# Expert stages of a transformer block: GpSimd issues gathers and scatters by pairs of tiles, scatters four tiles behind

**Profiler page.** How to read it: one execution, slowest core, us unless ns; L and a number is a source line. 1 busy time by engine, 2 the same in 40 slices (tenths; PEclk the granted TensorE clock), 3 DMA queues, 4 the chain that set the end, 5 groups by cost and what they waited for, 6 DMA issues and landing times. The chain is left out here.

```text
span 1630.2 us, 40326 instructions
## 1 busy us (share of the span) xinstructions
PE 1362.5 (84%) x12202; PEld 749.7 (46%) x12205; DVE 1095.5 (67%) x2445; ACT 867.4 (53%) x1382; POOL 712.4 (44%) x1348
## 2 busy tenths in 40 slices
PE   3669999999998659989476899999999975789981
PEld 2323333433333638778433243333433335578871
DVE  6768998899975762222286789999899947522223
ACT  2427777777767113333243377777777740333333
POOL 6612222323222627777574132332323234477773
PEclk9759999999999559999777699999999985699996
DMA  4943222222234201111369122221222331011126
GB/s 134 318 146 115 67 72 66 68 64 70 72 107 109 76 9 49 50 51 51 92 201 318 59 72 64 70 72 57 77 64 68 89 95 50 19 52 50 50 52 166
DMA packets 146064, 143.87 MB, mean 88 GB/s; under 512 B 21136, under 2 KB 130896, under 8 KB 145744
## 3 DMA queue, kind: packets, MB, share of 16 engines
q1 hardware_dynamic: 134576, 122.71, 24.6%
q0 software_dynamic: 9216, 18.89, 4.1%
q10 hardware_dynamic: 2208, 1.51, 0.3%
HBM read 71.47 MB, written 70.78 MB: 87 GB/s over the span
## 5 line engine op out<-in xcount | busy, mean ns | idle before, releaser
L424 DVE TENSOR_REDUCE ways<-ab_ring 128x2 f32<-128x512 f32 (+2 forms) x558 | 351.6, 685 | 43.4 <-PE ab_ring L373 25.4
L424 DVE TENSOR_REDUCE ways<-aa_ring 128x2 f32<-128x512 f32 (+2 forms) x540 | 340.3, 685 | 51.4 <-PE aa_ring L373 20.6
L897 ACT ACTIVATE ab_prob<-ab_st 128x1024 f32<-128x1024 f32 (+3 forms) x384 | 294.8, 808 | 80.8 <-PE ab_st L942 76.3
L897 ACT ACTIVATE aa_prob<-aa_st 128x1024 f32<-128x1024 f32 (+3 forms) x384 | 295.0, 808 | 76.0 <-PE aa_st L942 71.5
L859 POOL TENSOR_SCALAR_AFFINE_SELECT aa_prob<-aa_prob 128x512 f32<-128x512 f32 x128 | 82.7, 646 | 296.6 <-ACT aa_prob L897 296.6
L859 POOL TENSOR_SCALAR_AFFINE_SELECT ab_prob<-ab_prob 128x512 f32<-128x512 f32 x128 | 82.5, 645 | 279.0 <-ACT ab_prob L897 279.0
L960 PE MATMUL ab_pv<-ab_prob,v 128*32 128x512 f32 (+3 forms) x1536 | 158.6, 501 | 1.5 <-POOL ab_prob L859 1.1
L960 PE MATMUL aa_pv<-aa_prob,v 128*32 128x512 f32 (+3 forms) x1536 | 158.3, 500 | 1.6 <-POOL aa_prob L859 1.1
L938 PE MATMUL aa_st<-qL,kL 48*128 48x512 bf16 (+3 forms) x768 | 133.3, 331 | 13.1 <-ACT aa_mrow L881 4.1
L938 PE MATMUL ab_st<-qL,kL 48*128 48x512 bf16 (+3 forms) x768 | 133.7, 331 | 6.6 <-ACT ab_mrow L881 4.1
L942 PE MATMUL ab_st<-qS,kS 48*128 48x512 bf16 (+3 forms) x768 | 132.1, 327 | 0.0
(11 more groups left out here) (340 smaller groups left out, 2455.5 us busy)
## 6 DMA issues: line engine op xcount, KB each, us to landing
qL<-qL_parts SPq DMA_DIRECT2D x124, 96.0 KB
kL<-kL_parts SPq DMA_DIRECT2D x124, 96.0 KB
attention_rows<-aa_oT SPq DMA_DIRECT2D x32, 256.0 KB, 2.0
attention_rows<-ab_oT SPq DMA_DIRECT2D x32, 256.0 KB, 2.1
qS<-qS_parts SPq DMA_DIRECT2D x124, 48.0 KB
kS<-kS_parts SPq DMA_DIRECT2D x124, 48.0 KB
w<-in_w SPq DMA_DIRECT2D x2, 2048.0 KB, 8.2
xnT<-attention_rows SPq DMA_DIRECT2D x8, 512.0 KB, 5.7
```

The costliest lines, as they stand in the source:

```text
L424: self.nc.vector.tensor_reduce(dst, src, AX.X, ALU.max).then_inc(free, 1)
L897: nc.scalar.activation(prob[u % PBUF][:, ROWG * x:ROWG * (x + 1), 0:n], st[bank][:, :, 0:n], ACT.Exp, scale=SCALE).then_inc(st_free, 1)
```

**Old kernel.**

| what | value |
|---|---|
| median of 3 runs | 1635.16 us (1635.1 to 1643.4) |
| the profiled execution's own time | 1631.92 us |
| its span in the profile | 1630.2 us |
| PE busy, whole span | 1362.5 us (84%) |
| POOL (GpSimd) busy, whole span | 712.4 us (44%) |
| gathers of stage ea, L1336 | 72, 72.1 us busy, mean 1002 ns |
| scatters of stage ea, L1341 | 72, 71.2 us busy, mean 989 ns |
| window 650 to 700 us (inside ea): PE, POOL busy | 45.37 us, 38.42 us |

**Reference program.**

```python
def _L0_ffn_ref(x, router_w, w1, w2):
    xf = x.reshape(N, Dx)
    logits = xf @ router_w.T
    top_vals, top_idx = jax.lax.top_k(logits, TOP_K)
    gate = jax.nn.softmax(top_vals.astype(jnp.float32), axis=-1).astype(x.dtype)
    comb = jnp.zeros((N, E), dtype=x.dtype).at[jnp.arange(N)[:, None], top_idx].add(gate)
    out = jnp.zeros((N, Dx), dtype=x.dtype)
    for e in range(E):
        h = jax.nn.gelu(xf @ w1[e].T, approximate=False)
        out = out + comb[:, e:e + 1] * (h @ w2[e].T)
    return out.reshape(Bx, Tx, Dx)
...
x = x + _L0_attn_a_ref(_layernorm(x, axis=-1), ...)
x = x + _L0_ffn_ref(_layernorm(x, axis=-1), ...)
x = x + _L0_attn_b_ref(_layernorm(x, axis=-1), ...)
x = x + _L0_ffn_ref(_layernorm(x, axis=-1), ...)
```

**Modification.** The loop of GpSimd goes by two tiles. It waits once for both gathers and issues both, then waits once for both scatters and issues both. The scatters lie four tiles behind the gathers. No other engine's program is changed, and buffers stay six deep.

```diff
@@ -1312,7 +1312,7 @@
     N = XTILES // UNROLL
-    LATER = UNROLL - 1
+    LATER = UNROLL - 2
     R0 = N * turn_no
@@ -1331,21 +1331,24 @@
             def gather(t):
-                if t >= UNROLL:
-                    pool.wait_ge(turned, t - UNROLL + 1)
                 pool.indirect_dma_start(xg[t % UNROLL][:], None, xn_dram,
                                         bass.IndirectOffsetOnAxis(take[:, t:t + 1], 0)).then_inc(gathered[t % UNROLL], 16)
 
             def scatter(t):
-                pool.wait_ge(y_ready, t + 1)
                 pool.indirect_dma_start(y_dram, bass.IndirectOffsetOnAxis(give[:, t:t + 1], 0),
                                         yo[t % UNROLL][:], None).then_inc(put[t % UNROLL], 16)
 
-            for t in range(XTILES + LATER):
+
+            for t in range(0, XTILES + LATER, 2):
                 if t < XTILES:
-                    gather(t)
+                    if t >= UNROLL:
+                        pool.wait_ge(turned, t + 2 - UNROLL)
+                    for i in range(2):
+                        gather(t + i)
                 if t >= LATER:
-                    scatter(t - LATER)
+                    pool.wait_ge(y_ready, t + 2 - LATER)
+                    for i in range(2):
+                        scatter(t + i - LATER)
             for r in range(UNROLL):
                 pool.wait_ge(put[r], 16 * (N + R0))
```

**After the run.** New time over old: 1.0072, so slower.

The changed kernel takes 1648.0 us (median of 8 runs, 1644.9 to 1653.8) against 1635.9 us (8 runs, 1634.5 to 1643.4): ratio 1.0072, 95% interval 1.0056 to 1.0087, so it is slower by about 12 us.

What follows compares the result with a forecast made beforehand. The prediction took GpSimd to bound the expert stages. About 6 us for starts and ends over two stages, plus 2 for stalls, less 3 for saved waits, gave about 5 us more: 1640 us, range 1632 to 1650.

Steps and rivals of the forecast that it cites:

- What bounds the stage: In the expert stages GpSimd sets the pace, about 2.57 us a tile; TensorE can do one in 2.18 us.
- The start: At each expert stage's start the first scatter also waits for tile 1, about 1.7 us more, delaying gathers behind it.
- The end: At each stage's end the last two scatters start only when both results are there, about 1.2 us later.
- The waits saved: On GpSimd, about 0.02 us saved on each of 144 instructions, 3 us in all.
- The stalls in between: Between a stage's start and end, late gathers stall GpSimd now and then, as the loop nearly closes; 2 us.
- the loop of result, scatter, gather and landing: A pair of scatters needs the result three tiles behind: 10.13 us for two pairs against 10.28 of GpSimd's work.
- The rival: Start's delay and loop's stalls stay hidden by TensorE's slack between pairs; only the saved 3 us remain, less tail: 1633 us.

**Why the prediction was right in sign and too small.**

**What was predicted.** 1640 us, 5 us more, as the likeliest case, with a range of 1632 to 1650 us: 3.4 us at the stages' starts, 2.4 at their ends (together "about 6"), 2 for stalls in between, less 3 for the waits saved. Measured: 1648.0 us, 12 us more (ratio 1.0072), inside the range, beyond the bound of 0.5%: the likelier class, within 0.5%, had been given 0.66, and this one 0.28. The direction, the engine that bounds the stage and the first of the sum's four terms held; the other three were off, all toward too small a time.

**What bounds the stage: held.** In the expert stages GpSimd sets the pace, with 5.15 us for two tiles before and after. In all eight kernels that were measured the middle of a stage takes 165.5 to 170.1 us, however TensorE's idle time lies.

**The start: held.** A scatter that waits for the second tile's result as well holds back all gathers behind it: 3.4 us were predicted for both stages together, 3.4 us measured between the first and the eighth gather.

**The end: mis-sized by half.** Predicted 2.4 us, from the one scatter more that starts after the last result. Measured 3.6 us, in two parts. The predicted part is there: in the first stage the last scatter starts 1.5 us after the last result's copy in place of 0.4, 1.1 us more in a stage. The rest, 0.6 to 0.7 us in a stage, is TensorE: with two gathers together it still has the tile before in hand when the last one lands, and the last result comes 10.0 us after the last gather's start in place of 9.3. A fall of the clock hardly adds to this: with pairs and own waits an end at full clock took 11.3 us, three with a fall 11.4 to 11.6, and one tile at a time 10.7.

**The waits saved: mis-sized, and the largest miss.** Predicted 3 us, 0.02 us for each of 144 instructions. Measured 0.4 us for the whole middle, which is inside the spread between kernels. The short durations I had read (0.95 us without a wait) belong to gathers at the start of a stage, with no scatter among them; in the new loop the first instruction of a pair takes 0.99 or 1.00 us and the second 0.96 or 0.98, and together they cost what two did.

**The stalls in between: mis-sized, because a mechanism was left out.** Predicted 2 us, from gathers that land late. Measured 4.4 us of idle time: 1.8 us behind late gathers alone, about the predicted term, and 2.6 us in two stalls that stand behind a fall of TensorE's clock. I had computed that the loop of result, scatter, gather and landing nearly closes, 10.13 us against 10.28, and the stalls bear that out: there was next to no slack to take anything up. What I left out is that gathers in pairs let TensorE idle 1.75 to 2.2 us now and then, and that its granted clock then often falls (a mean of 0.57 to 0.66 over 4 to 4.5 us). In the three kernels that go one tile at a time (scatters four, five and six tiles behind) TensorE never idled over 1.43 us behind a stage's first tile and the clock never fell within a stage once it had risen; in each of the five that go by pairs it fell at least once. With scatters four tiles behind and one wait for both results, a late gather with a fall behind it costs GpSimd 1.3 to 2.4 us in the middle of a stage, where one without a fall cost at most 0.8; with own waits it cost 0.8 to 1.1 us, and with scatters six tiles behind nothing. No kernel changed the clock alone, so its share within such a stall is read from the rows: the slower tiles took 1.3 us longer, as long as the stall that followed.

**The rival: did not come.** It had the start's delay and the stalls hidden by TensorE's slack, for 1633 us. TensorE has that slack (busy 118.6 us of 145 in the middle of the first stage), but the waits stand on GpSimd, where nothing hides them.

**The main cause.** The measured slowdown comes from the one wait for both results of a pair at a distance of only four tiles: the first scatter of a pair then waits for a tile that is only three behind the first gather of the pair just issued, and GpSimd, the engine that sets the pace, stands still whenever TensorE is a little late. With a wait for each scatter and all else as changed, the kernel took 1638.7 us, 9 of the 12 us less. With the one wait kept and the distance six in place of four it took 1632.9 us, 15 us less than the changed kernel. The distance matters by itself as well: one tile at a time, four tiles behind took 1640.6 us and six tiles behind 1631.4, against 1635.9 for five. The order by pairs as such is not the cause: at a distance of four, with own waits, it is 0.2% faster than one at a time, within the two intervals; at six, there with one wait for both results, it is 0.16% slower, likewise.

**What stays open.** How the 9 us split between the first pair's wait and the later ones: with own waits in the first pair only the ratio was 1.0071, in all others 1.0031, but where the clock falls differs from kernel to kernel and stage to stage, these kernels' runs (four and six) spread over 5 to 6 us, and their intervals touch. Whether one tile at a time with scatters three tiles behind costs what the changed kernel does, as the account of the nearer tile has it, was not run. Why single gathers land late, up to 4.1 us after their start where 2.6 is usual, was not tried.

**What to carry to other kernels.**

On an engine that sets the pace, place an instruction that waits far behind the work it waits for; count which result its wait needs, not which one it moves, because one wait for two tiles is the distance of the nearer tile. Count a wait's price from rows of the same loop before you save it: here at most 0.4 us were saved over two stages, and 9 us lost to what the merged wait needed. When loads are issued in bunches, look at the granted clock of the engine that consumes them, also where that engine is not the bound.

**What the runs showed of the hardware that I had not expected.**

- TensorE's granted clock fell to a mean of 0.57 to 0.66, over windows of 4 to 4.5 us, after idle times of 1.75 to 2.20 us between two tiles, but not every time: of the 27 idle times of this size in the five kernels with pairs, 15 were followed by a fall, and the clock stayed at 1.00 after one of 2.17 us and one of 1.95 us. At the lower level eight matmuls took 1.91 to 2.07 us in place of 1.06 to 1.15.
- An indirect DMA of these stages occupies GpSimd for mostly 0.94 to 1.01 us (up to 1.23) and is preceded by a gap of 0.30 us, with a met wait or without one. The Trainium skill, page "DMA: Bandwidth & Descriptors", section "SWDGE vs HWDGE vs iDMA", says that for these a GpSimd core computes the descriptors in software; the trace agrees in so far as GpSimd is busy for about 1 us with each.
